# Writing the first two steps of an adaLN transformer layer out by hand, with filler matmuls on TensorE

## The chip, the cores and the metric

The kernel runs on one core of a Trainium2 chip. The metric is the device time of one execution in microseconds (us); lower is better. The kernel before takes 180.07 us (median of 3 runs, 179.98 to 180.16).

## The reference

One transformer layer on x of shape (8, 256, 128), all float32. A condition vector c (8 x 128) gives six modulation vectors for each sample.

```
mod = (silu(c) @ wmod)            -> sa, ca, ga, sb, cb, gb    (8 x 128 each)
ga, gb: sign kept, magnitude at least 0.25
h = layernorm(x) * (1 + ca) + sa
x = x + ga * attn(h)              16 heads of 8, window |q - k| <= 32, softmax, W_o
h = layernorm(x) * (1 + cb) + sb
x = x + gb * moe(h)               8 experts of 64, top 2 of the top 2 of 4 groups, silu gate
```

## The kernel before, in words

Samples are the outer unit: eight of them, each with 256 tokens as two tiles of 128 (`NT`). The program is written by hand for each engine, one instruction stream per engine, with counting semaphores between them; nothing reorders it. An engine works its stream in the order in which the Python functions are called, so the order of the calls is the schedule.

The pipeline is three samples deep. Step i does the attention of sample i, the tail of the attention and the second norm of sample i-1 (`tail`), and the expert layer of sample i-2 (`ffn`); it also prepares queries, keys and values of sample i+1 (`pre`). One function `step(i, pre, tail, ffn)` on each of SyncE (SP, the DMA queue), GpSimd (POOL), ScalarE (ACT), TensorE (PE) and VectorE (DVE) gives the order, and `steps` calls it for i from 0 to 7. In step 0 the tail and expert parts are left out, in step 1 the expert parts.

The attention of one sample is done in two halves t of the queries. On TensorE `scores(i, t)` (line 587, then four mask matmuls, line 594) writes the banks 0 to 3 of PSUM. VectorE reads them with `block_max` (L835) and makes the shift in `row_maximum` (L846, L853). TensorE adds the shift back in (`subtract_max`, L602, one call for each pair of head groups), ScalarE takes the exponentials (`exponentials`, L467), and TensorE multiplies with the values (`weigh_values`, L619) into the bank called OB. As all scores lie in the same four banks, `scores` of the next half waits for the exponentials of the half before.

Around it: `transpose_x` (L558) and `modulate_x` (ACT L414) make h transposed; `project_qkv` (L571 keys, L572 queries, L574 values) follows; `keep_k` (DVE L827), `keep_q` and `keep_v` (ACT L420, L426) take the results out of PSUM. The values go through DRAM to be laid out anew (`place_values` on SP: one DMA out, L272, four back, L277) before `weigh_values` can start. The tail of a sample is `keep_o` (ACT L474), `transpose_o` (L692), `normalise_o` (DVE), `transpose_on`, `keep_on`, `output_projection` (L706), `residual`, `norm2`, `transpose_x1`, `logits` and the routing on VectorE.

Before step 0 stands a start: the inputs are loaded in one SP queue, two of the six modulation vectors are made (`modulation`, L716), sample 0 is normalised (`norm1_apply`, ACT L399), transposed, modulated and projected. The other four modulation vectors are made in step 0; the rows of gates in four parts (`gates_part`, L727, and `keep_gates`, ACT L449) in steps 0 and 1; the split of the expert weights into two parts (`split_weights`, ACT L454, and `split_low`, DVE L975) in step 0.

Of the kernel before, what the change touches and what calls it, by code (L numbers as in the profile page):

```python
# [22 lines left out]
ALU = mybir.AluOpType  # L23
# [90 lines left out]
def program(nc, x, wqkv, wo, gate_w, bias, w_gu, w_down, c_t, wmod, consts, v_spill, out):  # L114
    with ExitStack() as ctx:
# [23 lines left out]
        minus_half = sb("minus_half", [128, NT])  # L139

# [60 lines left out]
        dens_made, pads_made, earlier_beats = sem("dens_made"), sem("pads_made"), sem("earlier_beats")  # L201
        tanh_c_ready, mod_ps, gate_ps, gate_row_ready = (
# [5 lines left out]
        xt_ps, k_ps, qv_ps = sem("xt_ps"), sem("k_ps"), sem("qv_ps")  # L208
        scores_ps, shifted_ps, pv_ps = sem("scores_ps"), sem("shifted_ps"), sem("pv_ps")
# [30 lines left out]
        def steps(step):  # L240

            for i in range(B):
                step(i, i + 1 < B, i >= 1, i >= 2)
# [3 lines left out]
        def up_banks(b, t):  # L247

            return {(B - 2, 1): (0, 1), (B - 1, 0): (2, 3), (B - 1, 1): (0, 1)}.get((b, t), (W0, W1))

# [8 lines left out]
        def _(sp):  # L259
# [22 lines left out]
            def step(i, pre, tail, ffn):  # L282
                if i + 3 < B:
                    load_x(i + 3)
                if pre:
                    place_values(i + 1)
                if ffn:
                    wait(sp, out_ready, i - 2, 1, 1)
                    store(i - 2, slice(0, NT))
# [23 lines left out]
        def _(pool):  # L313
# [47 lines left out]

            def step(i, pre, tail, ffn):
                if ffn:
                    weigh_experts(i - 2, 0)
                if tail:
                    scale_x1(i - 1)
                if ffn:
                    weigh_experts(i - 2, 1)
                if tail:
                    low_part(i - 1)  # L370
                if i + 2 < B:
                    scale_x(i + 2)
                if ffn:
                    add_output(i - 2)
# [7 lines left out]
            scale_x(1)  # L382
            steps(step)
# [10 lines left out]
        def _(act_e):  # L394
# [22 lines left out]
            def keep_q(b):  # L417
                wait(act_e, qv_ps, b, 1, 1)
# [3 lines left out]
            def keep_v(b):  # L422
# [3 lines left out]
                nc.scalar.activation(v_sb[:], view(ps[:, W0, S:S + 1], [[NHG * DH, G], [D, NT], [1, NHG * DH]]), ACT.Copy)\  # L426
# [59 lines left out]

            def step(i, pre, tail, ffn):
                if tail:
                    keep_o(i - 1)
                if ffn:  # L490
                    tanh_gate(i - 2, 0)
                exponentials(i, 0, 0)
                if tail:
                    keep_on(i - 1)
                exponentials(i, 0, 1)
                if ffn:
                    tanh_gate(i - 2, 1)
                if tail:
                    apply_norm2(i - 1)
                    modulate_h2(i - 1)  # L500
                if ffn:
                    keep_act_t(i - 2, 0)
                    keep_act_t(i - 2, 1)
                if tail:
                    route_input(i - 1)
                if pre:
                    modulate_x(i + 1)
                if i < 2:
                    keep_gates(2 * i)
                if i == 0:  # L510
                    split_weights()
                if tail:
                    high_part(i - 1)
                exponentials(i, 1, 0)
                exponentials(i, 1, 1)
                if i < 2:
                    keep_gates(2 * i + 1)
# [10 lines left out]
            norm1_apply(0)  # L528
# [5 lines left out]
            norm1_apply(1)  # L534
            steps(step)
# [18 lines left out]
        def _(pe):  # L554
# [11 lines left out]
            def project_qkv(b):  # L566
# [533 lines left out]
```

## Time and profile before

| | before |
|---|---|
| device time, median of 3 runs | 180.07 us (179.98 to 180.16) |
| time of the profiled execution | 181.78 us |
| its span from first to last instruction | 180.0 us |
| TensorE matmuls busy | 153.8 us (85%) |
| VectorE busy | 128.1 us (71%) |
| ScalarE busy | 89.5 us (50%) |
| GpSimd busy | 54.8 us (30%) |

The profile is one execution, recorded by the hardware profiler. Its page gives busy time by engine, the span in 40 slices, and the chain of work that ended last; the trace behind it gives every instruction with its start, its duration and what released it.
### The profile page before, as it was taken

What the parts mean: (1) busy time and instruction counts of PE and PEld (TensorE: products, weight loads), DVE (VectorE), ACT (ScalarE), POOL (GpSimd) and SP (SyncE); (2) the same over time, 40 slices, a digit from 0 to 9 for tenths busy, and PEclk for the clock granted to TensorE, in tenths of its full rate; (3) what the DMA queues carried; (4) which work ended last, traced back from release to release, by engine and by line L of the source; (5) the groups of instructions that cost most, each with busy time, mean ns of one, the idle gap of its engine ahead of it and who ended that gap; (6) DMA issues with size and microseconds to landing.
All of it is one profiled execution on the core that took longest, in us unless ns stands there. A gap on an engine that the chain in (4) does not pass through costs nothing.

```text
span 180.0 us, 5001 instructions
## 1 busy us (share of the span) xinstructions
PE 153.8 (85%) x1948; PEld 132.1 (73%) x1948; DVE 128.1 (71%) x350; ACT 89.5 (50%) x175; POOL 54.8 (30%) x109
## 2 busy tenths in 40 slices
PE   0488895789888999899989998998999899967854
PEld 0377694667876898699869976996899689756653
DVE  2147253746487989898989998999799888752652
ACT  3311346432747385558456753856482736434220
POOL 6230210002231643254233605260632161262030
PEclk9999999965999999999999999999999999985887
DMA  5914200251015002510440142015002420100001
GB/s 150 294 35 38 41 0 0 33 31 33 0 33 31 29 4 38 53 31 5 46 74 0 20 35 39 5 31 44 18 0 33 24 38 0 33 2 0 0 0 58
DMA packets 47430, 6.21 MB, mean 34 GB/s; under 512 B 42416, under 2 KB 47024, under 8 KB 47408
## 3 DMA queue, kind: packets, MB, share of 16 engines
q1 hardware_dynamic: 47264, 5.90, 20.9%
q8 instruction: 15, 0.25, 0.6%
q14 instruction: 7, 0.06, 0.1%
q10 hardware_dynamic: 144, 0.00, 0.0%
HBM read 3.81 MB, written 2.10 MB: 33 GB/s over the span
## 4 chain that ended last, share of the span: by engine, by line
PE 56%; DVE 23%; issue 9%; ACT 7%; POOL 2%; DMA 1%; POOLq 0%; ACTq 0%; DVEq 0%
PE ps L587 10%; PE ps L619 9%; PE ps L679 7%; DVE blkmax L835 6%; PE ps L558 4%; PE ps L672 3%; PE ps L706 3%; PE ps L602 3%; DVE shift L853 2%; PE ps L571 2%; PE ps L657 2%; PE ps L659 2%; PE ps L658 2%; PE ps L630 2%; DVE wsel L912 2%
## 5 line engine op out<-in xcount | busy, mean ns | idle before, releaser
L835 DVE TRANSPOSE_TENSOR_REDUCE blkmax<-ps 128x44 f32<-128x1408 f32 x16 | 26.3, 1645 | 8.0 <-PE ps L594 8.0
L342 POOL TENSOR_TENSOR act_w<-act,cw 128x512 f32<-128x512 f32 x15 | 15.7, 1045 | 47.5 <-issue 33.5
L587 PEld LDWEIGHTS ps<-q_sb,k_bd 32*128 32x128 f32 x640 | 22.4, 212 | 6.6 <-issue 3.3
L587 PE MATMUL ps<-q_sb,k_bd 32*128 32x96 f32 (+2 forms) x640 | 24.5, 300 | 2.5 <-DVE k_bd L827 1.0
L467 ACT ACTIVATE probs<-ps 128x704 f32<-128x704 f32 x32 | 23.1, 754 | 5.7 <-PE ps L602 4.9
L619 PE MATMUL ps<-probs,v_bd 128*36 128x64 f32 (+2 forms) x640 | 25.1, 238 | 0.0
L619 PEld LDWEIGHTS ps<-probs,v_bd 128*36 128x36 f32 x640 | 22.9, 121 | 2.6 <-issue 1.6
L679 PE MATMUL ps<-wd_sb,act_t 128*128 128x128 f32 x128 | 18.7, 298 | 0.7 <-ACT act_t L484 0.7
L679 PEld LDWEIGHTS ps<-wd_sb,act_t 128*128 128x128 f32 x128 | 17.7, 211 | 1.0 <-ACT act_t L484 0.9
L474 ACT ACTIVATE o_t<-ps 36x512 f32<-36x512 f32 x16 | 9.5, 593 | 16.8 <-PE ps L619 16.6
L827 DVE TENSOR_TENSOR k_bd<-ps,con 128x1024 f32<-128x1024 f32 x8 | 9.8, 1225 | 9.9 <-PE ps L571 8.6
L480 ACT ACTIVATE tanh_g<-ps 128x512 f32<-128x512 f32 x16 | 9.6, 598 | 14.4 <-PE ps L659 13.5
L602 PE MATMUL ps<-shift,quad_ones 128*128 128x384 f32 x64 | 16.0, 373 | 0.7 <-DVE shift L853 0.7
L657 PE MATMUL ps<-w_hi,h_hi 128*128 128x512 f32 x32 | 14.6, 455 | 0.0
L927 DVE SCALAR_TENSOR_TENSOR gate_a<-tanh_g,ps 128x512 f32<-128x512 f32 x16 | 10.9, 681 | 3.7 <-ACT tanh_g L480 1.6
L317 POOL TENSOR_SCALAR veps<-mv 128x2 f32<-128x2 f32 x16 | 4.0, 252 | 30.4 <-DVE mv L817 30.0
L354 POOL TENSOR_TENSOR h_lo<-h_t,h_hi 128x256 fp32r<-128x256 f32 x8 | 5.9, 741 | 23.1 <-ACT h_hi L439 23.1
L658 PE MATMUL ps<-w_lo,h_hi 128*128 128x512 f32 x32 | 13.0, 405 | 0.0
L659 PE MATMUL ps<-w_hi,h_lo 128*128 128x512 f32 x32 | 12.8, 401 | 0.0
L853 DVE TENSOR_TENSOR shift<-row_max,con 128x256 fp32r<-128x256 f32 x32 | 12.2, 422 | 0.6
L399 ACT ACTIVATE xn<-x,shift,rstd 128x128 f32<-128x128 f32 x16 | 7.0, 486 | 10.9 <-POOL shift L324 10.9
L672 PE MATMUL ps<-con,act_w 128*128 128x128 f32 x64 | 9.3, 285 | 3.2 <-POOL act_w L342 2.9
(98 smaller groups left out, 281.2 us busy)
## 6 DMA issues: line engine op xcount, KB each, us to landing
x_sb<-x SPq DMA_DIRECT2D x8, 128.0 KB, 2.3
v_spill<-v_sb SPq DMA_DIRECT2D x8, 128.0 KB, 2.3
v_bd<-v_spill SPq DMA_DIRECT2D x32, 32.0 KB, 2.8
out<-out_sb SPq DMA_DIRECT2D x7, 128.0 KB, 2.4
wgu_sb<-w_gu SPq DMA_DIRECT2D x1, 512.0 KB, 3.6
wm_sb<-wmod SPq DMA_DIRECT2D x1, 256.0 KB, 3.8
wd_sb<-w_down SPq DMA_DIRECT2D x1, 256.0 KB, 5.6
con<-consts SPq DMA_DIRECT2D x1, 244.0 KB, 3.3
```

The source lines that it names most:

```text
L342: nc.gpsimd.tensor_tensor(act_w[:, t, :].rearrange("p (e i) -> p e i", e=E), act[:, t, :].rearrange("p (e i) -> p e i", e=E), view(cw[:, t ...
L467: nc.scalar.activation(probs[:, t, hgs, cols], ps[:, hgs, cols], ACT.Exp, scale=float(DH) ** -0.5).then_inc(probs_ready, 1)
L587: nc.tensor.matmul(view(ps[:, hg, at:at + 1], [[(QBT - 1) * KB, hi - lo + 1], [1, KB]]), k_bd[rows, kb].rearrange("p g k -> p (g k)"), vie ...
L602: last = nc.tensor.matmul(ps[:, hg, 0:CELLS * KB], quad_ones[:], view(shift[:, hg, 0:1], [[0, 3], [1, QBT * KB]]), start=False, stop=True, ...
L619: last = nc.tensor.matmul(ps[p0:p0 + VW, OB, c0 + lo * KB:c0 + (hi + 1) * KB], v_bd[:, i % VB, kb, hg, :], view(probs[:, t, hg, at:at + 1] ...
L657: nc.tensor.matmul(ps[:, bank, :], h2_hi[:, tok], w_hi[:, w], start=True, stop=False)
L658: nc.tensor.matmul(ps[:, bank, :], h2_hi[:, tok], w_lo[:, w], start=False, stop=False)
L659: last = nc.tensor.matmul(ps[:, bank, :], h2_lo[:, tok], w_hi[:, w], start=False, stop=True)
L672: last = nc.tensor.transpose(ps[:, W0 + t, c * 128:(c + 1) * 128], act_w[:, t, c * 128:(c + 1) * 128], ident)
L679: last = nc.tensor.matmul(ps[:, down_bank(b, t), t * D:(t + 1) * D], act_t[:, t, c, :], wd_sb[:, c, :], start=(c == 0), stop=(c == NC_ - 1))
L835: nc.vector.tensor_reduce(blkmax[:, t, :, live(t):live(t) + LIVE], view(ps[:, 0, live(t) * KB:live(t) * KB + 1], [[BANK, NHG], [KB, LIVE], ...
L853: nc.vector.tensor_tensor(shift[:, pair * PAIR:(pair + 1) * PAIR].rearrange("p h (q k) -> p (h q) k", k=KB), view(row_max[:, pair * PAIR, ...
```

## The change

The loop `steps` now runs from 2 to 7. Steps 0 and 1 become `first_step` and `second_step`, written out on each of GpSimd, ScalarE, TensorE and VectorE, and for SP they are laid into the list of the loads. A constant tile `idle_bf` (128 x 512 bfloat16) is set by VectorE first of all, and `keep_clock(count, bank)` multiplies it with itself on TensorE into a bank nobody reads. It is called with 8, 1, 2 and 2 matmuls in the start, 3 and 2 in the first step, 2 in the second.

Further: sample 0 is normalised by VectorE instead of ScalarE (`norm1_apply_first`); `project_qkv` is cut in three so that `keep_q(0)` can begin once the queries of sample 0 are there; values of sample 0 go to bank OB; the four late modulation vectors go to bank W1; `load_x(1)` is issued ahead of the second part of wmod and `load_x(3)` with the first loads; the projections of sample 1 move ahead of the second half of the attention of sample 0, and the fresh order waits for `x1_ready` ahead of the keys of sample 2. Steps 2 to 7 keep their order. `norm_stats` gets one more wait.

```diff
+        idle_bf = sb("idle_bf", [128, BANK], BF16)
...
-            for i in range(B):
-                step(i, i + 1 < B, i >= 1, i >= 2)
+            for i in range(2, B):
+                step(i, i + 1 < B, True, True)
...
             load_x(0)
             sp.dma_start(wm_sb[:, 0:2 * D], wmod[:, 0:2 * D]).then_inc(mod1_loaded, 16)
             sp.dma_start(con[:], consts).then_inc(consts_loaded, 16)
             sp.dma_start(wqkv_sb[:], wqkv).then_inc(qkv_loaded, 16)
+            load_x(1)
             sp.dma_start(wm_sb[:, 2 * D:], wmod[:, 2 * D:]).then_inc(mod_loaded, 16)
-            load_x(1)
             for dst, src in ((wo_sb, wo), (gw_sb, gate_w), (bias_sb, bias), (wgu_sb, w_gu), (wd_sb, w_down)):
                 sp.dma_start(dst[:], src).then_inc(w_loaded, 16)
             load_x(2)
+            load_x(3)
             sp.wait_ge(dens_made, 1)
             place_values(0)
+            place_values(1)
+            load_x(4)
+            place_values(2)
...
+            def first_step():
+                scale_x(2)
+                scale_wo(0)
+            def second_step():
+                scale_x(3)
+                scale_x1(0)
+                scale_wo(1)
+                low_part(0)
...
-                wait(act_e, qv_ps, b, 1, 1)
+                wait(act_e, q_ps if b == 0 else qv_ps, b, 1, 1)
...
+            def first_step():
+                modulate_x(1)
+                exponentials(0, 0, 0)
+                exponentials(0, 0, 1)
+                keep_gates(0)
+                split_weights()
+                keep_q(1)
+                keep_v(1)
+                norm1_apply(2)
+                exponentials(0, 1, 0)
+                exponentials(0, 1, 1)
+            def second_step():
+                modulate_x(2)
+                keep_gates(1)
+                keep_o(0)
+                keep_gates(2)
+                exponentials(1, 0, 0)
+                keep_on(0)
+                exponentials(1, 0, 1)
+                apply_norm2(0)
+                keep_q(2)
+                modulate_h2(0)
+                high_part(0)
+                route_input(0)
+                exponentials(1, 1, 0)
+                exponentials(1, 1, 1)
+                keep_v(2)
+                keep_gates(3)
+                norm1_apply(3)
...
-            norm1_apply(0)
...
+            def project_k(b):
                 wait(pe, h_ready, b, 1, 1)
-                if b == 1:
-                    pe.wait_ge(gate_row_ready, 2)
-                wait(pe, ex_ready, b - 2, 1, 1)
+                if b == 2:
+                    pe.wait_ge(x1_ready, 1)
+                else:
+                    wait(pe, ex_ready, b - 2, 1, 1)
                 nc.tensor.matmul(ps[:, W2, 0:S], wqkv_sb[:, 1], h_t[:], start=True, stop=True).then_inc(k_ps, 1)
-                nc.tensor.matmul(ps[:, W0, 0:S], wqkv_sb[:, 0], h_t[:], start=True, stop=True)
+            def project_q(b):
+                wait(pe, h_ready, b, 1, 1)
+                nc.tensor.matmul(ps[:, W0, 0:S], wqkv_sb[:, 0], h_t[:], start=True, stop=True).then_inc(q_ps, 1)
+            def project_v(b):
                 for t in range(NT):
-                    last = nc.tensor.matmul(ps[:, W0, S + t * D:S + (t + 1) * D], h_t[:, t * 128:(t + 1) * 128],
+                    last = nc.tensor.matmul(ps[:, v_bank(b), S + t * D:S + (t + 1) * D], h_t[:, t * 128:(t + 1) * 128],
                                             wqkv_sb[:, 2], start=True, stop=True)
                 last.then_inc(qv_ps, 1)
+            def project_qkv(b):
+                project_k(b)
+                project_q(b)
+                project_v(b)
...
+            def keep_clock(count, bank):
+                for _ in range(count):
+                    nc.tensor.matmul(ps[:, bank, :], idle_bf[:, 0:128], idle_bf[:], start=True, stop=True)
+            def first_step():
+                scores(0, 0)
+                transpose_x(1)
+                pe.wait_ge(mod_loaded, 16)
+                modulation((GA, SB, CB, GB), W1)
+                project_qkv(1)
+                pe.wait_ge(v_kept, 1)
+                keep_clock(3, OB)
+                subtract_max(0, 0, 0)
+                subtract_max(0, 0, 1)
+                gates_part(0)
+                keep_clock(2, OB)
+                scores(0, 1)
+                gates_part(1)
+                weigh_values(0, 0, 0)
+                weigh_values(0, 0, 1)
+                transpose_x(2)
+                subtract_max(0, 1, 0)
+                subtract_max(0, 1, 1)
+            def second_step():
+                weigh_values(0, 1, 0)
+                scores(1, 0)
+                weigh_values(0, 1, 1)
+                gates_part(2)
+                pe.wait_ge(gate_row_ready, 3)
+                keep_clock(2, W1)
+                transpose_o(0)
+                subtract_max(1, 0, 0)
+                transpose_on(0)
+                subtract_max(1, 0, 1)
+                project_q(2)
+                output_projection(0)
+                scores(1, 1)
+                project_k(2)
+                project_v(2)
+                weigh_values(1, 0, 0)
+                weigh_values(1, 0, 1)
+                transpose_x1(0)
+                logits(0)
+                subtract_max(1, 1, 0)
+                subtract_max(1, 1, 1)
+                gates_part(3)
...
+            pe.wait_ge(idle_made, 1)
+            keep_clock(8, 0)
             pe.wait_ge(silu_step, 2)
             pe.wait_ge(mod1_loaded, 16)
             modulation((SA, CA), W1)
+            keep_clock(1, 0)
             pe.wait_ge(consts_loaded, 16)
             transpose_x(0)
+            keep_clock(2, 0)
             pe.wait_ge(qkv_loaded, 16)
             project_qkv(0)
+            keep_clock(2, 0)
             pe.wait_ge(consts_made, 4)
             pe.wait_ge(dens_made, 1)
+            first_step()
+            second_step()
...
+                wait(dve, var, b, NT, 0)
...
+            def norm1_apply_first():
+                dve.wait_ge(rstd1_step, 1)
+                for t in range(NT):
+                    nc.vector.tensor_scalar(xn1[:, t, :], x_sb[:, 0, t, :], mv1[:, t, 0:1], rstd1[:, t:t + 1],
+                                            ALU.subtract, ALU.mult).then_inc(xn1_ready, 1)
...
+            def first_step():
+                norm1(2)
+                block_max(0, 0)
+                row_maximum(0, 0)
+                finish_modulation()
+                block_max(0, 1)
+                row_maximum(0, 1)
+                keep_k(1)
+                norm1(3)
+            def second_step():
+                block_max(1, 0)
+                row_maximum(1, 0)
+                normalise_o(0)
+                split_low()
+                residual(0)
+                norm2(0)
+                keep_k(2)
+                block_max(1, 1)
+                row_maximum(1, 1)
+                route_compare(0)
+                route_weights(0)
...
+            dve.memset(idle_bf[:], 0.5).then_inc(idle_made, 1)
...
+            norm1_apply_first()
             dve.wait_ge(consts_loaded, 16)
             nc.vector.tensor_copy(rep_bf[:], con[:, C_REP:C_REP + 128]).then_inc(consts_made, 1)
             nc.vector.tensor_copy(mask_bf[:].rearrange("p a q -> p (a q)"),
                                   con[:, C_MASK:C_MASK + 2 * KB]).then_inc(consts_made, 1)
             nc.vector.tensor_copy(quad_ones[:], con[:, C_ONES:C_ONES + 128]).then_inc(consts_made, 1)
+            norm1(1)
```

## Rows read from the trace of the kernel before

**Rows 1.** The page: granted clock in 40 slices; shares of the chain that ended last.

```profile
PEclk9999999965999999999999999999999999985887
...
PE 56%; DVE 23%; issue 9%; ACT 7%; POOL 2%; DMA 1%; POOLq 0%; ACTq 0%; DVEq 0%
```

**Rows 2.** The chain in order of time: start us, us, engine, written tile, line, count.

```profile
11.98 2.36 PE ps L587 x40
...
31.30 1.32 PE ps L587 x40
...
50.87 1.32 PE ps L587 x40
...
59.53 1.27 PE ps L587 x40
...
76.63 1.27 PE ps L587 x40
```

**Rows 3.** Stretches of 1 us: busy time by engine, then clock, DMA share, GB/s.

```profile
12.00:13.00 1.00, 1.00 (x20) 1.00 (x21) 0.00 (x0) 0.12 (x1) 0.92 (x2) 1.00 0.00 0
...
44.00:45.00 1.00, 0.70 (x6) 0.29 (x2) 0.38 (x2) 0.26 (x1) 0.00 (x0) 0.72 0.00 0
```

**Rows 4.** Timeline of the start: start us, us, engine, line, operation, tiles, count.

```profile
0.81 0.14 DVE L1022 MEMSET blkmax<- 128x96 f32 x1 [0.81 <-PEq L1093]
...
4.20 1.02 PE L716 MATMUL ps<-silu_c,wm_sb 128*128 128x8 f32 x4 [4.20 <-DVE silu_c L1031]
...
5.72 0.88 ACT L399 ACTIVATE xn<-x_sb,shift,rstd 128x128 f32<-128x128 f32 x2 [2.77 <-POOL shift L324]
...
6.75 0.66 PE L558 MATMUL ps<-con,xn 128*128 128x128 f32 x2 [1.52 <-ACT xn L399]
7.51 0.81 ACT L414 ACTIVATE h_t<-ps,mod 128x256 f32<-128x256 f32 x1 [0.91 <-PE ps L558]
...
8.46 1.19 PE L571 MATMUL ps<-h_t,wqkv_sb 128*128 128x256 f32 x2 [1.06 <-ACT h_t L414]
...
9.69 1.22 DVE L827 TENSOR_TENSOR k_bd<-ps,con 128x1024 f32<-128x1024 f32 x1 [3.62 <-PE ps L571]
```

**Rows 5.** Timeline of step 0, 14 to 31 us, same columns.

```profile
14.48 1.88 PE L716 MATMUL ps<-silu_c,wm_sb 128*128 128x8 f32 x8
...
14.65 1.65 DVE L835 TRANSPOSE_TENSOR_REDUCE blkmax<-ps 128x44 f32<-128x1408 f32 x1 [3.06 <-PE ps L594]
...
16.57 0.76 DVE L853 TENSOR_TENSOR shift<-row_max,con 128x256 fp32r<-128x256 f32 x2
...
24.40 0.44 PE L558 MATMUL ps<-con,xn 128*128 128x128 f32 x2
...
24.67 1.06 PE L727 MATMUL ps<-con,gates 128*128 128x128 f32 x8
...
25.48 0.95 PE L602 MATMUL ps<-shift,quad_ones 128*128 128x384 f32 x4
...
27.20 1.40 ACT L467 ACTIVATE probs<-ps 128x704 f32<-128x704 f32 x2
...
29.23 0.67 PE L571 MATMUL ps<-h_t,wqkv_sb 128*128 128x256 f32 x2 [1.66 <-ACT gate_row L449]
```

**Rows 6.** Timeline of steps 1 and 2, 32 to 55 us, same columns.

```profile
32.66 1.44 PE L619 MATMUL ps<-probs,v_bd 128*36 128x32 f32 x40
...
34.15 1.21 ACT L474 ACTIVATE o_t<-ps 36x512 f32<-36x512 f32 x2 [1.91 <-PE ps L619]
...
41.50 2.59 PE L619 MATMUL ps<-probs,v_bd 128*36 128x64 f32 x40
...
53.36 2.91 SPq L277 DMA_DIRECT2D v_bd<-v_spill  x4
...
54.17 0.39 PE L659 MATMUL ps<-w_hi,h_lo 128*128 128x512 f32 x1
...
54.40 0.40 PE L657 MATMUL ps<-w_hi,h_hi 128*128 128x512 f32 x1
```

More of the change, by code:

```diff
@@ L286, in step @@
                     place_values(i + 1)
-                if ffn:
-                    wait(sp, out_ready, i - 2, 1, 1)
-                    store(i - 2, slice(0, NT))
+                wait(sp, out_ready, i - 2, 1, 1)
+                store(i - 2, slice(0, NT))
             load_x(0)
@@ L487, in step @@
             def step(i, pre, tail, ffn):
[L488 to L491, printed above, removed]
+                keep_o(i - 1)
+                tanh_gate(i - 2, 0)
                 exponentials(i, 0, 0)
-                if tail:
-                    keep_on(i - 1)
+                keep_on(i - 1)
                 exponentials(i, 0, 1)
[L496 to L505, printed above, removed]
+                tanh_gate(i - 2, 1)
+                apply_norm2(i - 1)
+                modulate_h2(i - 1)
+                keep_act_t(i - 2, 0)
+                keep_act_t(i - 2, 1)
+                route_input(i - 1)
                 if pre:
                     modulate_x(i + 1)
-                if i < 2:
-                    keep_gates(2 * i)
@@ L510, in step @@
[L510 to L513, printed above, removed]
+                high_part(i - 1)
                 exponentials(i, 1, 0)
                 exponentials(i, 1, 1)
-                if i < 2:
-                    keep_gates(2 * i + 1)
                 if pre:
@@ L732, in step @@
             def step(i, pre, tail, ffn):
                 scores(i, 0)
-                if i == 0:
-                    pe.wait_ge(mod_loaded, 16)
-                    modulation((GA, SB, CB, GB), W2)
-                if tail:
-                    weigh_values(i - 1, 1, 0)
-                    weigh_values(i - 1, 1, 1)
-                if ffn:
-                    up(i - 2, 0)
-                if tail:
-                    transpose_o(i - 1)
+                weigh_values(i - 1, 1, 0)
+                weigh_values(i - 1, 1, 1)
@@ L744, in step @@
+                up(i - 2, 0)
+                transpose_o(i - 1)
                 subtract_max(i, 0, 0)
                 subtract_max(i, 0, 1)
-                if tail:
-                    transpose_on(i - 1)
-                    output_projection(i - 1)
-                if ffn:
-                    up(i - 2, 1)
+                transpose_on(i - 1)
+                output_projection(i - 1)
+                up(i - 2, 1)
                 scores(i, 1)
@@ L753, in step @@
                 weigh_values(i, 0, 1)
[L754 to L760 removed]
+                transpose_x1(i - 1)
+                transpose_act(i - 2, 0)
+                transpose_act(i - 2, 1)
+                logits(i - 1)
                 if pre:
                     transpose_x(i + 1)
[L763 to L764 removed]
                 subtract_max(i, 1, 0)
                 subtract_max(i, 1, 1)
[L767 to L770 removed]
+                down(i - 2, 0)
                 if pre:
                     project_qkv(i + 1)
[L773 to L774 removed]
+                down(i - 2, 1)
+            pe.wait_ge(idle_made, 1)
+            keep_clock(8, 0)
             pe.wait_ge(silu_step, 2)
```

75 lines of the change are left out of this document (27 added, 48 removed).

## The prediction

> **What bounds the kernel now.** I began with the page's chain and clock. The chain that ended last is 56% TensorE and 23% VectorE [rows 1], so the time is a walk from one engine to the next with TensorE carrying most of it. The clock row shows 9 nearly everywhere, with a dip in the slices from 36 to 45 us and others in the last five [rows 1]. Next I read the chain in order of time. The same 40 score matmuls take 2.36 us at 11.98 and 1.32 us at 31.30 [rows 2], yet the view by stretches gives a clock of 1.00 at 12 us [rows 3]. The durations decide: before the first recorded change the view shows 1.00 for want of a record, and TensorE really runs at its lower level, 1.2 GHz. The transposes of sample 1 at 24.40 take 0.44 us against 0.66 for sample 0 [rows 4, 5], so the clock has risen to 2.4 GHz by then. The reader is to see two things: the first 24 us are slow on the engine that carries the chain, and there is a second slow stretch that ends about 44.6 us [rows 3], in which weigh_values takes 2.59 us instead of 1.44 [rows 6].
>
> From step 2 on the kernel is regular. Second halves of the scores start at 59.53 and 76.63, a period of 17.10 us [rows 2]. Scores of sample 2 start at 50.87 [rows 2], where the diff leaves every engine's order as it was. So I take the time from 50.87 to the end as given, and ask only when `scores(2, 0)` will start.
>
> **Start.** VectorE's first fill of 96 columns takes 0.14 us [rows 4]; the constant tile has 512, so some 0.5 us, and TensorE begins filler at about 1.4 us, where it was idle until 4.20. No row shows a bfloat16 matmul of 512 columns. Bounds: 0.23 us, the distance of two 512-column matmuls at 2.4 GHz (54.17 to 54.40 [rows 6]), and twice that, 0.46, at half the clock. I take 0.46 in the start. Eight of them end at 5.1. `modulation` (1.02 us [rows 4]) then starts 0.9 late and ends at 6.1 instead of 5.2. The two copies of its result end at 6.4, and VectorE normalises sample 0 in an estimated 0.35 us (two 128-column operations; lower bound nothing, upper bound ScalarE's 0.88 [rows 4]), so transposes can start at 6.85 against 6.75 before: the lost 0.9 us is nearly covered by the shorter normalisation. At 0.66 they end at 7.5; `modulate_x` 0.81 to 8.4; keys at 8.5. If the clock has risen by now, as I forecast, the key matmul takes 0.67 instead of 1.19 [rows 4, 5], and keys, queries and values together 1.55 instead of 2.9 (by the intervals of L571 to L574). `keep_k` is 1.22 [rows 4] and ends at 10.45; two fillers end just then. `scores(0, 0)` starts at 10.55 instead of 11.98.
>
> **First step, in TensorE's order, at 2.4 GHz.** Scores with masks 1.43 (1.32 and the masks' tail), to 12.0. Transposes 0.44 [rows 5], to 12.45. Late modulation: 1.88 at the low clock [rows 5]; eight weight loads of the same size take 1.06 for gates [rows 5], which I take, to 13.5. Projections of sample 1 1.55, to 15.05; ScalarE's h for them is ready at 13.3. Filler 3 x 0.23, to 15.7. VectorE meanwhile goes from block_max to the end of the shift in 2.68 us (14.65 to 17.33 [rows 5]), ready by 14.8, so these 0.7 us of filler are on the path. Both `subtract_max` 0.95 [rows 5], to 16.7; gates 1.06, to 17.7; filler, to 18.2. Exponentials (1.40 a pair [rows 5]) end at 17.75, under the gates. Second scores 1.43, to 19.6; gates 1.06, to 20.7; weigh_values 1.44 [rows 6], to 22.1; transposes, to 22.5; subtract_max, to 23.45. The other exponentials, 0.64 after the first matmul's start, run 23.15 to 24.55, and `scores(1, 0)` starts at 24.65, against 31.30 [rows 2]: 6.65 us gained. What went is the gap from 27.5 to 29.2, in which TensorE waited for ScalarE to copy gates before it could project sample 1, and the wait from 18.7 to 19.55; what came is 1.15 of filler.
>
> **Second step.** Scores to 26.1; half of weigh_values 0.72, to 26.8; gates, to 27.85. `keep_o` (1.21 [rows 6]) and then the copy of gates part 2 (0.60) hold TensorE: this is the new wait `gate_row_ready` 3, to 28.8; behind it are queued two fillers, `transpose_o(0)`, the shift of sample 1 and all the rest. Filler to 29.25, transposes 0.56 to 29.8, VectorE's normalisation 0.8, transposes again to 31.2, half the shift to 31.7, queries of sample 2 to 32.15, output projection 0.71 to 32.85, `scores(1, 1)` 1.43 to 34.3, keys and values to 35.4, weigh_values 1.44 to 36.85. VectorE is the slower side here: keys of sample 2 (1.22) are taken ahead of block_max, which runs 36.0 to 37.7, and the first shift comes at 38.3. TensorE fills that with the transposes and logits of sample 0 (to 38.6; their chain over GpSimd and ScalarE gives xn at 36.65). Shift 38.6; last exponentials 39.25 to 40.65. `scores(2, 0)` starts at 40.75 instead of 50.87: 10.1 us earlier.
>
> What could follow late in step 2: block_max(2, 0) needs VectorE free of the routing of sample 0, which ends at 42.5 on a need of 42.3, covered by the transposes of sample 1 that come ahead of the shift. The values of sample 2 leave ScalarE 0.4 us after 40.65; before, from that copy to the end of the four DMAs was 5.3 us with issue until 56.27 [rows 6] and landing some 2.3 later, 7.6 in all, so they land at 48.7, while weigh_values(2, 0) comes 10 us after scores(2, 0), at 50.8. That slack of 2 us covers SP's new order too. `load_x(4)`, queued ahead of these values, waits for a residual done at 33.4. The added wait in `norm_stats` is on VectorE's own earlier instruction and costs nothing.
>
> **The sum.** Against its own time, the profiled execution of 181.78 would become 171.7. The median is 1.71 lower than the profiled one. Either the median runs carry that difference too in the changed kernel (170.0), or they lack a slow stretch like that of 38 to 44.6 (then the gain is smaller and 171.7 holds). I take the middle: 170.8 us. Apart from the clock, the order alone gives 6.65 + 3.45 less what the clock gave; by the terms below some 2.5 us.
>
> **On the clock page.** The low level in the start and the rise after steady work agree with what the Trainium skill says in "TensorE: Matmul & The Clock Gate", Part 1, that the throttled state is the default and activity releases it. The same part says that for modelling the warm-up costs under 1% of a typical kernel's span, which speaks against filler: by that the clock would bring at most 1.8 us here, where my terms make it 7.6. The rows side with the larger number, since the slow time is 24 of 180 us on the chain.
>
> **Rival 1: a slow stretch falls into the second step (24%).** TensorE is idle from 27.85 to 28.8 and in part until 31.2, and in the old profile the clock fell after such thin work around 34 to 38 us. For it: filler there is only two matmuls. Against: the old stretch from 27.5 to 30.8 was as thin and the clock stayed. Price, by the old stretch: scores 2.36 for 1.32 [rows 2], weigh_values 2.59 for 1.44 [rows 6], transposes 0.2 [rows 4, 5], and for the output projection an estimated 0.5 (about doubled, as the scores are): 2.9 us. Time 173.7.
>
> **Rival 2: the clock rises only at the end of the first step (12%).** The filler may fail to raise it. Then scores(0, 0) starts at 12.5 (+1.95), and up to the first gates: scores +1.14, transposes +0.2, modulation +0.8, projections +1.35, filler +0.7, shift +0.7, gates +0.75. Sum 7.6, time 178.4. A rise midway gives about 175.
>
> **Rival 3: it is slower (4%).** The same mechanism taken further: filler and gates that were cheap at 2.4 GHz are all on the path at 1.2. After the 7.6 of rival 2 the next terms are filler 0.45, scores 1.14, gates 0.8, weigh_values 1.15 [rows 6]; the gain of 10.1 is used up within that weigh_values. If the clock rises only after the shift behind it (+0.9), the time is 182.0. The decision point is thus whether TensorE is at 2.4 GHz by weigh_values(0, 0). Against it: TensorE, which begins at 4.20 in the old start and waits again for ScalarE ahead of the transposes and the keys [rows 4], has work nearly without a gap from 1.4 us.
>
> **Rival 4: the filler does nothing that counts but the tail moves (5%).** The dips in the last five slices [rows 1] depend on where thin work falls; moved by 10 us they could grow or vanish, some 1.5 us either way.
>
> **How the numbers follow.** My forecast has 55%, with its own range 168.3 to 172.8. With rivals 1 and 2 and the filler's bounds the range for 8 in 10 is 168.0 to 176.5. A difference under 0.2% can't be told from none here. Faster 0.94, same 0.02, slower 0.04.
>
> **What would show it.** Right: the first score matmuls of sample 0 near 10.5 us and 1.3 us long; keys of sample 1 about 13.5; scores of sample 2 near 40.8; a period of 17.1 after that. Wrong: 2.4 us scores in the first step (rival 2), a clock of 0.50 between 28 and 40 us (rival 1), a VectorE or DMA wait ahead of block_max(2, 0) or of weigh_values(2, 0), or a longer period.

## The result and the profile after

The changed kernel takes 169.11 us (median of 10 runs, 168.65 to 170.86) against 180.67 us for the kernel before (median of 10, 179.68 to 181.84). The ratio of the runs is 0.9366, 95% interval 0.9327 to 0.9405: 6.3% faster. The forecast was 170.8 us, with a range of 168.0 to 176.5. The profiled execution took 169.42 us, its span is 167.6 us. Here and in the table below the medians are over all runs, while the ratios leave out runs in a slower state, over 1.5% above the fastest, so that a gain by the ratio can differ by up to 0.8 us from the difference of the medians.

The page of the changed kernel, clock and the shares of the chain that ended last:

```profile
PEclk9969999999999999999999999999999999999978
...
PE 64%; DVE 19%; issue 8%; ACT 6%; POOL 1%; ACTq 0%; POOLq 0%; DVEq 0%
```

The dip in the slices from 36 to 45 us [rows 1] is gone, and of the dips in the last five slices two small ones are left. A dip in the third slice is new. TensorE's share of the chain has risen from 56% to 64% and VectorE's has fallen from 23% to 19%: what went is mostly time on the other engines and waiting.

The chain of the changed kernel in order of time (start us, us, engine, tile, line, count); L637 is what L587 was:

```profile
11.09 1.36 PE ps L637 x40
...
24.30 1.25 PE ps L637 x40
...
39.70 1.32 PE ps L637 x40
...
48.34 1.27 PE ps L637 x40
...
65.48 1.27 PE ps L637 x40
```

Against [rows 2]: scores of sample 1 start 7.0 us earlier (31.30 to 24.30), scores of sample 2 start 11.17 us earlier (50.87 to 39.70), and the period behind is 17.14 us where it was 17.10. So 11.2 us of the 12.4 by which the span shrank are won before step 2; the other 1.2 are won at the end.

The timeline of the changed kernel's start (start us, us, engine, line, operation, tiles, count):

```profile
0.90 0.48 DVE L1137 MEMSET idle_bf<- 128x512 bf16 x1 [0.90 <-PEq L1212]
...
1.44 3.38 PE L787 MATMUL ps<-idle_bf 128*128 128x512 bf16 x8 [1.44 <-DVE idle_bf L1137]
...
4.66 0.51 PE L768 MATMUL ps<-silu_c,wm_sb 128*128 128x8 f32 x4
...
5.39 0.60 DVE L917 TENSOR_SCALAR xn<-x_sb,mv,rstd 128x128 f32<-128x128 f32 x2
...
6.14 0.41 PE L597 MATMUL ps<-con,xn 128*128 128x128 f32 x2 [0.74 <-DVE xn L917]
...
8.32 1.06 PE L615 MATMUL ps<-h_t,wqkv_sb 128*128 128x256 f32 x2
...
10.03 1.06 PE L787 MATMUL ps<-idle_bf 128*128 128x512 bf16 x2
11.02 1.43 PE L637 MATMUL ps<-q_sb,k_bd 32*128 32x64 f32 x40
```

The two modulation vectors take 0.51 us where they took 1.02 [rows 4]: the eight fillers have brought TensorE up to 2.4 GHz by 4.7 us. The transposes take 0.41 instead of 0.66. But the queries take 1.06 us again, and the stretches of 1 us (busy time by engine, then clock, DMA share, GB/s) say why:

```profile
7.00:8.00 1.00, 0.39 (x2) 0.39 (x3) 0.26 (x3) 0.47 (x1) 0.67 (x3) 0.95 0.70 184
8.00:9.00 1.00, 1.00 (x4) 0.82 (x3) 0.43 (x1) 0.00 (x0) 0.68 (x2) 0.50 0.89 314
...
11.00:12.00 1.00, 1.00 (x33) 0.98 (x32) 0.23 (x2) 0.42 (x2) 0.00 (x0) 0.85 0.40 74
```

The clock fell at 7.9 us, 0.3 us after the wait for ScalarE's h, and came back about 11.3 us. That is the new dip on the page.

The second step of the changed kernel, same columns as the timeline above:

```profile
26.45 1.21 ACT L493 ACTIVATE o_t<-ps 36x512 f32<-36x512 f32 x2 [1.25 <-PE ps L669]
...
28.57 0.38 PE L787 MATMUL ps<-idle_bf 128*128 128x512 bf16 x1 [1.07 <-ACT gate_row L468]
...
35.10 1.64 DVE L936 TRANSPOSE_TENSOR_REDUCE blkmax<-ps 128x44 f32<-128x1408 f32 x1
```

The new wait stands where it was forecast: TensorE idles 1.07 us until ScalarE has copied the gates.

### The profile page after: what moved, and what is told of

Read it like the earlier page. It is cut to its first block, busy times and chain, and to the rows that moved or that the text cites. A ratio compares the mean times of both kernels' runs of the same rounds, so it can differ in the third digit from the quotient of the medians.

```text
span 167.6 us, 5054 instructions
## 1 busy us (share of the span) xinstructions
PE 148.7 (89%) x1966; PEld 125.1 (75%) x1968; DVE 129.6 (77%) x353; ACT 88.6 (53%) x173; POOL 54.8 (33%) x109
## 4 chain that ended last, share of the span: by engine, by line
PE 64%; DVE 19%; issue 8%; ACT 6%; POOL 1%; ACTq 0%; POOLq 0%; DVEq 0%
PE ps L637 9%; PE ps L669 9%; PE ps L729 7%; DVE blkmax L936 4%; PE ps L597 3%; PE ps L652 3%; PE ps L787 3%; PE ps L722 3%; PE ps L707 3%; PE ps L756 3%; PE ps L611 3%; PE ps L709 3%; PE ps L708 2%; PE ps L619 2%; PE ps L615 2%
## 5 line engine op out<-in xcount | busy, mean ns | idle before, releaser
L669 PE MATMUL ps<-probs,v_bd 128*36 128x64 f32 (+2 forms) x640 | 23.3, 227 | 0.5 <-ACT probs L486 0.5
L669 PEld LDWEIGHTS ps<-probs,v_bd 128*36 128x36 f32 x640 | 20.9, 114 | 3.0 <-issue 0.9
L637 PEld LDWEIGHTS ps<-q_sb,k_bd 32*128 32x128 f32 x640 | 19.4, 187 | 4.8 <-issue 3.5
L637 PE MATMUL ps<-q_sb,k_bd 32*128 32x96 f32 (+2 forms) x640 | 21.4, 274 | 0.3 <-ACT probs L486 0.3
L499 ACT ACTIVATE tanh_g<-ps 128x512 f32<-128x512 f32 x16 | 9.6, 597 | 14.0 <-PE ps L709 13.1
L707 PE MATMUL ps<-w_hi,h_hi 128*128 128x512 f32 x32 | 14.0, 438 | 0.2 <-issue 0.2
L332 POOL TENSOR_TENSOR rstd<-veps,minus_half 128x2 f32<-128x2 f32 x16 | 11.3, 708 | 1.3
L503 ACT ACTIVATE act_t<-ps 128x512 f32<-128x512 f32 x16 | 8.8, 594 | 5.4 <-PE ps L722 5.4
L722 PE MATMUL ps<-con,act_w 128*128 128x128 f32 x64 | 8.8, 276 | 3.2 <-POOL act_w L352 2.9
```

Of the source, the lines that this page charges most:

```text
L637: nc.tensor.matmul(view(ps[:, hg, at:at + 1], [[(QBT - 1) * KB, hi - lo + 1], [1, KB]]), k_bd[rows, kb].rearrange("p g k -> p (g k)"), vie ...
L669: last = nc.tensor.matmul(ps[p0:p0 + VW, OB, c0 + lo * KB:c0 + (hi + 1) * KB], v_bd[:, i % VB, kb, hg, :], view(probs[:, t, hg, at:at + 1] ...
L707: nc.tensor.matmul(ps[:, bank, :], h2_hi[:, tok], w_hi[:, w], start=True, stop=False)
L722: last = nc.tensor.transpose(ps[:, W0 + t, c * 128:(c + 1) * 128], act_w[:, t, c * 128:(c + 1) * 128], ident)
```

## The experiments

The kernels of one group ran on one chip; each group has its own median of the kernel before. "To scores(2,0)" is the start of the first score matmul of sample 2 in the profiled execution. "Order" stands for everything in the change except the filler: the order of the calls, but also the loads, the banks and the norm of sample 0 on VectorE.

| kernel | group | median us | ratio to before (95%) | to scores(2,0) |
|---|---|---|---|---|
| before | 1 | 181.15 | | 50.87 |
| order, no filler (e1) | 1 | 171.43 | 0.9505 (0.9405 to 0.9605) | 42.32 |
| old order, start filler (e2) | 1 | 177.79 | 0.9835 (0.9714 to 0.9956) | 46.61 |
| order, start filler only (e3) | 1 | 167.28 | 0.9274 (0.9177 to 0.9370) | 40.13 |
| order, steps' filler only (e4) | 1 | 169.76 | 0.9408 (0.9308 to 0.9508) | 43.61 |
| changed (e5) | 2 | 169.44 | 0.9434 (0.9394 to 0.9474) | 38.67 |
| order, 8 + 1 + 2 in the start (e6) | 2 | 168.25 | 0.9364 (0.9307 to 0.9422) | 37.81 |
| e6 and filler at the end (e7) | 2 | 166.51 | 0.9278 (0.9239 to 0.9317) | 38.10 |
| changed, steps' filler doubled (e8) | 2 | 171.05 | 0.9532 (0.9482 to 0.9583) | 41.19 |
| changed, projections of sample 1 late (e9) | 3 | 171.70 | 0.9516 (0.9447 to 0.9584) | 41.81 |
| changed, sample 0 normed on ScalarE (e10) | 3 | 169.58 | 0.9409 (0.9357 to 0.9461) | 39.07 |
| e7 without the new wait (e11) | 3 | 166.28 | 0.9222 (0.9174 to 0.9270) | 38.03 |
| old order, filled throughout (e12) | 3 | 176.08 | 0.9763 (0.9706 to 0.9820) | 46.84 |

The medians of before in groups 2 and 3 were 180.11 and 179.89 us. The row of before gives its start in the first trace.

### Order against filler: e1 and e2

```diff
 e1_no_filler: the changed kernel
-            keep_clock(8, 0)
...
-            keep_clock(1, 0)
...
-            keep_clock(2, 0)
...
-            keep_clock(2, 0)
...
-                keep_clock(3, OB)
...
-                keep_clock(2, OB)
...
-                keep_clock(2, W1)
```

> The new order with every filler matmul left out (the tile is still set). Theory A (the prediction's split: order 2.5 us, clock 7.6 us): first score matmuls of sample 0 take 2.4 us, the clock rises only late in the first step, time about 177 to 178 us. Theory B (the clock is worth under 1% of the kernel, the order brought the gain): 170 to 171 us, and the first scores near 11 us as with filler.

```diff
 e2_old_order_filler: the kernel before
+            pe.wait_ge(idle_made, 1)
+            keep_clock(8, 0)
             pe.wait_ge(silu_step, 2)
...
             modulation((SA, CA), W1)
+            keep_clock(1, 0)
...
             transpose_x(0)
+            keep_clock(2, 0)
...
             project_qkv(0)
+            keep_clock(2, 0)
```

> The old order with the start's filler alone (8, 1, 2 and 2 matmuls at the same places). Theory A: the slow stretch of the first 24 us goes; scores(0,0) 1 us earlier, two score groups 1.1 us each, weigh_values 0.95, shift 0.7, and the rest of step 0's slow work that lies on the chain: some 5 to 6 us, so about 175 us. Theory B: at most 1.8 us, 179 us.

Measured: the order alone 171.43 us, 9.7 us under the median of the kernel before on the same chip; the start's filler alone 177.79, 3.4 us under it. By the ratios these are 8.9 us (7.1 to 10.7) and 3.0 us (0.8 to 5.1). Neither theory came out. The first scores of e1 are slow as theory A said, yet the time is almost what theory B said. Its timeline, columns as before:

```profile
10.72 2.36 PE L637 MATMUL ps<-q_sb,k_bd 32*128 32x64 f32 x40
...
15.27 1.20 PE L611 MATMUL ps<-h_t,wqkv_sb 128*128 128x256 f32 x2
...
17.83 1.63 PE L652 MATMUL ps<-shift,quad_ones 128*128 128x384 f32 x4
...
19.26 1.80 PE L779 MATMUL ps<-con,gates 128*128 128x128 f32 x8
...
20.99 1.34 PE L637 MATMUL ps<-q_sb,k_bd 32*128 32x32 f32 x40
...
27.22 1.32 PE L637 MATMUL ps<-q_sb,k_bd 32*128 32x64 f32 x40
```

The reader is to see three distances. Without filler scores(0,0) starts at 10.72, 0.3 us earlier than with it (11.02). From there to scores(0,1) it takes 10.27 us where the changed kernel takes 6.98, 3.3 us less. From scores(0,1) at 20.99 on the clock is up, and the way to scores(2,0) is 21.3 us against 21.7. In sum 42.32 against 39.70, 2.6 us.

The 3.3 us are not yet what the low clock costs, as the changed kernel has five fillers in that distance and e1 has none. The kernel e6 (below) also has none there, and its clock is up:

```profile
10.27 1.32 PE L637 MATMUL ps<-q_sb,k_bd 32*128 32x64 f32 x40 [0.64 <-DVE k_bd L924]
...
16.49 1.34 PE L637 MATMUL ps<-q_sb,k_bd 32*128 32x32 f32 x40
```

That is 6.22 us against e1's 10.27: the low clock costs 4.05 us. To scores(2,0) it is 42.32 against 37.81, 4.5 us.

### Which filler works: e3, e4, e5, e6, e8

```diff
 e3_start_only: the changed kernel
-                keep_clock(3, OB)
...
-                keep_clock(2, OB)
...
-                keep_clock(2, W1)
```

> The new order with the start's filler but none in the two steps. Theory A with the steps' filler as pure cost on the path (7 x 0.22 us where TensorE is the one waited for): 0.7 to 1.2 us faster than the changed kernel, 168 us. Theory C (the steps' filler holds the clock up): a slow stretch appears in the first 40 us, 2 to 4 us slower than the changed kernel, 171 to 173 us.

```diff
 e4_steps_only: the changed kernel
-            keep_clock(8, 0)
...
-            keep_clock(1, 0)
...
-            keep_clock(2, 0)
...
-            keep_clock(2, 0)
```

> The new order with filler in the two steps but none in the start. Theory A: the start runs at 1.2 GHz and the clock rises somewhere in the first step, so 3 to 6 us of the 7.6 are lost: 172 to 175 us. If the dense new order alone raises the clock soon, 171 us.

e3 took 167.28 us, 4.2 less than e1 beside it: the start's filler is worth that much in the new order. The runs don't overlap (e1 from 170.22 up; of e3 four up to 167.44 and one of 170.09). Theory C found nothing: in none of the traces of the new order is there a clock of 0.50 between 23 and 148 us, with or without filler in the steps. e4 took 169.76, also under e1; but its profiled execution (174.73 us) is one in which the steps' filler did nothing for the clock and cost 1.0 us between the first two score groups (11.23 us against e1's 10.27). So the steps' filler alone sometimes helps; the trace of a run in which it does was not taken, and how it does is open.

> The changed kernel unaltered, as the reference for the three others of this group. 169 us.

```diff
 e6_start_11: as e3, and also
             project_qkv(0)
-            keep_clock(2, 0)
```

> The new order with filler 8, 1 and 2 in the start and none behind project_qkv(0) nor in the steps. Theory D (once the clock is up the dense order holds it, so the steps' filler is pure cost): scores of sample 2 some 0.5 us earlier than in the changed kernel and 0.3 us more from the dropped pair in the start, 168.2 us or less; no slow stretch between 15 and 140 us. Theory C (the steps' filler is needed): a slow stretch in the second step in several runs, 171 us.

```diff
 e8_double_steps: the changed kernel
-                keep_clock(3, OB)
+                keep_clock(6, OB)
...
-                keep_clock(2, OB)
+                keep_clock(4, OB)
...
-                keep_clock(2, W1)
+                keep_clock(4, W1)
```

> The changed kernel with twice the filler in the two steps (6 and 4 in the first, 4 in the second). Theory D: seven more matmuls at 0.22 us each, five of them on the path and two half hidden behind VectorE: 1.1 to 1.5 us slower than e5_changed, 170.4 us, with no gain in the clock. Theory C: the same clock or a better one, within 0.5 us.

e5 took 169.44, e6 168.25, e8 171.05 us: 1.2 less without the nine matmuls, 1.6 more with seven added. Where the clock was up in all three, from scores(0,0) to scores(2,0) took 27.5 us in e6, 28.6 in e5 and 30.1 in e8. The first seven in the steps cost 1.0 us, about 0.15 each: the five of the first step cost 0.65 us (scores(0,0) to scores(0,1) 6.87 in e5, 6.22 in e6), so that 0.4 of their 1.1 us fit into waits. Seven more cost 1.5 us, which is 0.215 us each: those all lay on the path, the forecast's half hidden ones too. Theory D stands.

What the start's filler does to the clock differs from execution to execution. Eleven traces have the same 8, 1 and 2 matmuls ahead of the first key matmul. In seven the clock was up by 5.6 us; in four (e3, e8, e9, e11) it rose only between 10 and 13.5 us. The keys of sample 0 in e8 and in e5, the same program up to there:

```profile
8.34 1.19 PE L611 MATMUL ps<-h_t,wqkv_sb 128*128 128x256 f32 x2 [0.20 <-ACT h_t L433]
...
7.91 0.67 PE L611 MATMUL ps<-h_t,wqkv_sb 128*128 128x256 f32 x2 [0.63 <-ACT h_t L433]
```

With the late rise scores(0,0) starts at 11.04 to 12.02, with the early one at 9.87 to 10.36, apart from the changed kernel's 11.02, where the clock fell again. Even e3 with 12.02 is ahead of e1 from there on (scores(0,1) at 18.82 against 20.99), so the filler pays by an earlier rise than e1's 20 us, not by a clock that is up from 5 us in every execution.

### The end: e7

```diff
 e7_start_tail: as e6, and also
             output_projection(B - 1)
+            keep_clock(2, 2)
             transpose_act(B - 2, 0)
+            keep_clock(3, 2)
             down(B - 2, 0)
+            keep_clock(5, 2)
             transpose_x1(B - 1)
+            keep_clock(3, 2)
...
             down(B - 2, 1)
+            pe.wait_ge(ex_ready, B)
+            keep_clock(8, W2)
```

> As e6_start_11, with filler also where TensorE waits after the last step: 2, 3, 5 and 3 matmuls around the norm of the last sample and 8 ahead of its last transposes. If the slow stretch behind 149 us goes with it and the filler fits in the waits: 1 to 2.5 us less than e6_start_11, 166 us. If the filler delays what it stands ahead of, or the stretch stays: equal or up to 1 us more.

166.51 us, 1.7 less than e6, and the six runs lie between 166.15 and 167.34 where e6's lie between 166.65 and 168.82. Why the end matters shows first in e3, whose profiled execution took 170.09 us and its other four 166.89 to 167.44; a like stretch, from 148.6 to 155.4, stands in the trace of e5, an ordinary run of 169.71. Stretches of 2 us, columns as above, of e3:

```profile
150.00:152.00 2.00, 1.93 (x9) 1.66 (x9) 0.29 (x1) 0.88 (x2) 1.59 (x3) 0.50 0.00 0
...
156.00:158.00 2.00, 2.00 (x6) 1.52 (x6) 0.49 (x3) 0.32 (x1) 0.00 (x0) 0.50 0.00 0
```

and of e7:

```profile
150.00:152.00 2.00, 1.90 (x13) 1.04 (x10) 0.33 (x1) 1.22 (x4) 0.72 (x1) 1.00 0.00 0
```

In e3 the clock is at 0.50 from 149.7 to 159.0 us, and the last twelve large expert matmuls fall into it: they take 5.4 us (from 154.73) where e7 takes 3.0 (from 152.10). In e7 the clock holds 1.00 until TensorE's work is done. From scores(2,0) to the end of the span it is 129.1 us in the kernel before, 127.9 in the changed one, 128.2 in e3, 129.2 in e5 and 126.3 in e7.

The changed kernel's own trace has no such stretch at 150 us. Its 1.6 us against e7 are the last sixteen matmuls, which run at 0.50 in it and at 1.00 in e7, where eight fillers stand ahead of the transposes before them. First the changed kernel, then e7:

```profile
161.43 3.60 PE L729 MATMUL ps<-wd_sb,act_t 128*128 128x128 f32 x16
...
159.77 2.01 PE L729 MATMUL ps<-wd_sb,act_t 128*128 128x128 f32 x16
```

The end's filler is itself almost free, as its timeline shows:

```profile
148.60 1.24 PE L787 MATMUL ps<-idle_bf 128*128 128x512 bf16 x5
149.74 0.41 PE L597 MATMUL ps<-con,xn 128*128 128x128 f32 x2
149.99 0.81 PE L787 MATMUL ps<-idle_bf 128*128 128x512 bf16 x3
...
158.35 0.66 PE L722 MATMUL ps<-con,act_w 128*128 128x128 f32 x4 [0.62 <-POOL act_w L352]
```

It fills the wait for the last sample's norm, and ahead of the last transposes TensorE still waits 0.62 us for GpSimd.

The same trace shows a limit at the start. Its scores(0,0) begin at 9.87, 0.4 us ahead of e6, and scores(0,1) at 16.80, 0.3 us behind it. VectorE takes the statistics of sample 2 ahead of block_max(0, 0), and they wait for the load of x. In e6 they start at 10.34, while its scores still run; in e7 later than that:

```profile
11.45 0.49 DVE L909 BATCH_NORM_STATS2 stats<-x_sb 128x6 f32<-128x128 f32 x2 [1.83 <-DMA x_sb<-x]
```

So a still earlier start brings nothing unless that load or those statistics move; no run here tried it.

### Parts of the order: e9, e10, e11, e12

```diff
 e9_late_projection: the changed kernel
                 modulation((GA, SB, CB, GB), W1)
-                project_qkv(1)
...
                 weigh_values(0, 0, 1)
-                transpose_x(2)
+                project_qkv(1)
                 subtract_max(0, 1, 0)
                 subtract_max(0, 1, 1)
+                transpose_x(2)
```

> The changed kernel with the projections of sample 1 put back behind weigh_values(0, 0), and the transposes of sample 2 behind the shift of the second half. Theory E (the order gains by putting TensorE's projections beside VectorE's block_max and by having queries, keys and values early): 1.55 us of projections move onto the path, the copies and the norm on ScalarE (1.6 us) come behind them and ahead of the exponentials, while the first half gains at most 0.7: scores of sample 2 some 2 to 2.5 us later than in the changed kernel, 171.3 us. If TensorE's total work alone decides: no change, 169.3 us.

171.70 us. In its trace, columns as before:

```profile
11.33 1.32 PE L637 MATMUL ps<-q_sb,k_bd 32*128 32x64 f32 x40
...
26.34 1.32 PE L637 MATMUL ps<-q_sb,k_bd 32*128 32x64 f32 x40
...
41.81 1.32 PE L637 MATMUL ps<-q_sb,k_bd 32*128 32x64 f32 x40 [0.34 <-ACT probs L486]
```

The first step takes 15.0 us from scores to scores against 13.2 in the changed kernel (13.1 in e5); the second takes 15.5 in both. Theory E holds: the same matmuls, moved from beside VectorE's block_max onto the path, cost 1.8 us, somewhat less than the 2 to 2.5 expected.

```diff
 e10_scalar_norm: the changed kernel
-            norm1_apply_first()
...
+            norm1_apply(0)
             act_e.wait_ge(mod1_ready, 2)
```

> The changed kernel with sample 0 normalised by ScalarE as before. Its two activations take 0.88 us against 0.60 on VectorE and start some 0.3 later: the transposes start 0.5 to 0.6 us later and all else with them: 169.9 us. If the start is bound by the loads: no change.

169.58 us, which can't be told from the changed kernel. ScalarE's two activations run from 5.66 to 6.54 and TensorE's transposes start at 6.68; in e5 VectorE begins at 5.71, behind its copies of the modulation, and the transposes start at 6.45. That is 0.23 us, half of what I expected, and part of it is the clock: e10's modulation took 0.86 us and e5's 0.69. In e6, whose modulation also took 0.86, the transposes start at 6.62, and there the edit is worth 0.06. Without filler VectorE's norm is worth more: the transposes of e1 start at 6.17 against 6.75 [rows 4].

```diff
 e11_no_new_wait: e7
-                pe.wait_ge(gate_row_ready, 3)
```

> e7_start_tail without TensorE's wait for gate_row_ready 3 ahead of transpose_o(0), which nothing needs once the filler there is gone. The trace of e6_start_11 has 0.84 us of idle TensorE ended by that copy; keep_o ends 0.6 us ahead of it. If that wait is on the chain: scores of sample 2 some 0.5 us earlier, 166.0 us. If VectorE's keys and block_max of sample 1's second half bind instead: no change from e7_start_tail, 166.5 us.

166.28 us. Its six runs overlap with e7's, so the time alone doesn't tell. (Five lie between 166.01 and 166.87; the sixth took 169.90 with a mean granted clock of 1.00, and what made it longer is open.) The trace tells, columns as before:

```profile
23.50 1.32 PE L637 MATMUL ps<-q_sb,k_bd 32*128 32x64 f32 x40
...
30.16 1.34 PE L637 MATMUL ps<-q_sb,k_bd 32*128 32x32 f32 x40
```

From scores(1,0) to scores(1,1) it is 6.66 us against 7.21 in e7: the wait was on the chain for 0.55 us. It hardly shows at scores(2,0), 38.03 against 38.10, because in this execution, whose clock rose late, scores(1,0) start 0.46 us later than in e7. VectorE's second half behind it takes the same 7.9 us in both.

```diff
 e12_old_order_filled: the kernel before, with e6's start, e7's end and
             def transpose_o(i):
+                if i == 0:
+                    keep_clock(5, W2)
...
                 if b == 1:
+                    keep_clock(6, W0)
                     pe.wait_ge(gate_row_ready, 2)
```

> The old order with filler wherever its first two steps and its end stand still: 8, 1 and 2 in the start, 6 ahead of the projections of sample 1, 5 ahead of transpose_o(0), and the end's filler of e7_start_tail. It holds the clock as in e7_start_tail, so that the difference between the two is the order alone. Theory A (order 2.5 us): 169 us. Theory F (order 6 to 8 us, which is what e1_no_filler left): 173 to 174 us.

176.08 us, theory F and somewhat more. Its first score groups, columns as before:

```profile
10.31 1.32 PE L595 MATMUL ps<-q_sb,k_bd 32*128 32x64 f32 x40 [0.64 <-ACT q_sb L422]
16.73 2.41 PE L595 MATMUL ps<-q_sb,k_bd 32*128 32x32 f32 x40 [0.85 <-ACT probs L469]
29.05 1.32 PE L595 MATMUL ps<-q_sb,k_bd 32*128 32x64 f32 x40 [0.52 <-DVE k_bd L847]
...
46.84 1.32 PE L595 MATMUL ps<-q_sb,k_bd 32*128 32x64 f32 x40 [0.52 <-DVE k_bd L847]
```

The expectation that it would hold the clock as e7 does was wrong: the clock falls about 12.5 us, during the late modulation, and stays down until 22.7, across the waits for VectorE's first shift (1.39 us) and for the exponentials. In e2, the same order with two more fillers ahead of scores(0,0), it is down from 15.6 to 22.5. So e12 and e7 differ by the order and by a slow stretch that stands in both filled traces of the old order; how much the order alone brings in the first step at one clock is not shown. What is clean is the second step: 17.8 us from scores(1,0) to scores(2,0) with the clock up throughout, against 15.1 in e6's order.

## Why the prediction was right, and where its steps missed

The time, the sign and the walk came out. Scores of sample 1 were forecast at 24.65 and start at 24.23, scores of sample 2 at 40.75 against 39.70, and the period behind did not change. Point by point:

**The start.** Filler begins at 1.44 as forecast (1.4); its distance is 0.43 us, not 0.46. The step that missed is the state of the clock: I had it rise only behind the transposes. It rose at 4.5, so that the modulation was done at 5.2 and not at 6.1, and then it fell again from 7.9 to 11.3, so that the projections cost 2.6 us where I had 1.55. VectorE's normalisation took 0.60 where I had 0.35. The errors went both ways and left scores(0,0) at 11.02 for 10.55. In e5, where the clock stayed up, it is 10.10. When the clock rises and falls changes from run to run of one program, so that the start came out within 0.5 us partly by luck. For the rise the Trainium skill says so in "TensorE: Matmul & The Clock Gate", Part 1: the same kernel shows different numbers of slow matmuls at its start. These traces agree: the modulation takes 0.51 us in the changed kernel's trace and 0.69 in e5.

**The first step** was forecast at 14.1 us from scores(0,0) to scores(1,0) and took 13.2. Its five fillers were forecast at 1.15 us on the path; they cost 0.65 (e5 against e6).

**The second step.** The new wait and what queues behind it came as told; its true price is 0.55 us (e11), as `keep_o` alone still holds TensorE for 0.22 us there. It took 15.5 us where I had 16.1. VectorE's last block_max began at 35.10, not at 36.0, since its keys started 0.6 earlier.

**The split of the gain was wrong.** I gave 7.6 us to the clock and 2.5 to the order. The medians of one chip give 9.7 to the order alone, 3.4 to the start's filler alone, and 13.9 to both (e3); the ratios give 8.9, 3.0 and 13.1. All the filler of the changed kernel, with that in the steps, brought less than the start's: 1.3 us by the ratios of e1 and e5, whose intervals overlap, and 2.6 to 3.7 us to scores(2,0) in the traces. The step that failed is the sum of rival 2, which I then took off the total to get the order's share. It put 1.95 us on the start, with late modulation and fillers at the slow clock; e1, which has no filler, starts its scores 0.3 us earlier than the changed kernel. It also counted the filler's own doubling, which no kernel without filler pays. What the low clock really costs the new order is 4.05 us between scores(0,0) and scores(0,1) (e1 against e6). The order's 8.6 us to scores(2,0) (50.87 to 42.32) are: 1.3 in the start; 2.8 in the first step (19.3 to 16.5), with the early projections as the part shown by e9 (1.8); and 4.5 in the second (19.6 to 15.1). Of those 4.5, 1.8 are the slow stretch of 38 to 44.6 us, because the old second step takes 17.8 us in e2 and e12, where the stretch is missing; 2.7 are the order. The 2.8 of the first step aren't the order alone either: in e1 the clock is up from about 20 us, so that scores(0,1) take 1.34 us and weigh_values(0,0) 1.44; in the kernel before it is still down there, and they take 2.41 and 2.36. By the sum of those rows that is up to 2.0 us, an estimate from above. So the order also gains by the clock that comes with it, and only the 2.7 and the 1.8 of e9 are shown at one clock.

**Rivals.** Rival 1 (a slow stretch in the second step) came in no trace of the new order. Its price was also too high: I summed every slowed matmul to 2.9, and the chain lost 1.8; that the rest lay beside work of ScalarE and VectorE is my reading. Rivals 2 and 3 did not occur with all the filler in place. A clock that rises only at the end of the first step is what e1 and e4 show, without the start's filler, and a rise at 10 to 13.5 us came in four traces with it. Rival 3's sum is also wrong: its terms come to 12.0 us and so to 182.8, not 182.0. Of rival 4 only the half on the tail came: 1.2 of the 12.4 us in the traces came from the end, where the slow stretches changed place, while e5 gained nothing there (129.2 us against 129.1). That the filler does nothing is refuted by e1 and e3.

**The worth of the filler as a share.** The start's filler brought 4.2 us in the new order (e1 to e3), 2.3% of the time of the kernel before, and 3.0 in the old one by the ratio, 1.7% with an interval from 0.4 to 2.9%. The rule of the Trainium skill, "TensorE: Matmul & The Clock Gate", Part 1, that the warm-up is under 1% of a typical span, gives an estimate of at most 1.8 us. In the new order the measurement is clear of it and decides; in the old order its interval takes in the 1%. My 7.6 was further from 4.2 than the 1.8.

## What to carry to other kernels

A time of a slowed stretch is not its price: take the distance between two fixed points of the chain at either clock, and never get one part's share by taking a rival's sum off the total; build each part alone. Put filler where TensorE stands still ahead of work that counts, in the start and at the end, and leave it out where TensorE is the one waited for, as each such matmul costs up to its full 0.215 us (seven cost 1.0 us, seven more 1.5). Fixing the order comes first: alone it gave about three times what the start's filler gave alone, and in none of its traces does the clock fall between 23 and 148 us, while the old order with filler lost it at 12.5 (e12) and 15.6 us (e2). The best version here is e7 or e11, 166.5 and 166.3 us.

## What the runs showed of the hardware

A matmul of 128 x 512 bfloat16 follows the next at 0.43 us at 1.2 GHz and at 0.215 us at 2.4 GHz. With eight of them from 1.44 us on the clock rose about 4.5 us in the changed kernel's trace, and 3 us of thinner work later it was back at 0.50; in four other traces with the same start it rose only between 10 and 13.5 us. In the old order it fell at 12.5 us though eleven fillers stood ahead of that place (e12). With the new order and no filler at all TensorE was busy almost without a gap from 10.7 us, and the clock rose only about 20 us; it then held until 164. Some of the run to run spread goes with this clock: of e6's runs two with a mean granted clock of 0.99 took 166.7 us and four with 0.96 to 0.98 took 168.2 to 168.8; with TensorE kept busy to the end, five of six runs lay within 0.6 us (e7). It isn't the whole of it: a run of e11 at 1.00 took 169.90, and the fastest runs of the kernel before (178.6 to 178.8 us) have a lower mean, 0.94, than those about 180 us, most of them at 0.97.
